# Graph network with two layer norms: the last stage moves two blocks per transfer

**Trace summary.** One profiled execution on the slowest core, in us unless ns is written; L12 is line 12 of the kernel. 1 busy time (PEld: TensorE's weight loads), 2 busy tenths in 40 slices (PEclk: granted clock), 3 DMA queues, 4 the chain that ended last, 5 costly groups with the idle time before them and its releaser, 6 DMA issues.

```text
span 3380.3 us, 53082 instructions
## 1 busy us (share of the span) xinstructions
PE 2699.5 (80%) x12740; PEld 2119.3 (63%) x12740; DVE 1653.9 (49%) x6612; ACT 808.5 (24%) x2160; POOL 2534.7 (75%) x2070
## 2 busy tenths in 40 slices
PE   4888766778768999999997877777777777763998
PEld 2444444444446999999997766767667676662333
DVE  5555555555555555555554433323233232332998
ACT  2333433333342111111110000000000000001999
POOL 7777777777773777777778888888888888886443
PEclk8656777766775555555555877777776777775999
DMA  5555455555556777777776544444444444433997
GB/s 153 152 157 151 150 150 156 151 157 149 150 151 155 150 150 150 150 148 152 149 149 132 125 99 105 96 102 102 96 105 97 102 101 98 105 70 81 292 296 255
DMA packets 410401, 476.77 MB, mean 141 GB/s; under 512 B 164243, under 2 KB 258288, under 8 KB 410356
## 3 DMA queue, kind: packets, MB, share of 16 engines
q1 hardware_dynamic: 216484, 311.65, 31.8%
q0 software_dynamic: 150528, 61.61, 17.5%
q10 hardware_dynamic: 43344, 103.04, 8.0%
HBM read 298.30 MB, written 180.49 MB: 142 GB/s over the span
## 4 chain that ended last, share of the span: by engine, by line
POOL 45%; PE 28%; issue 20%; DMA 4%; DVE 3%; ACT 1%; POOLq 0%; ACTq 0%; SPq 0%; DVEq 0%
POOL early L397 23%; POOL ax L404 15%; PE pQ L981 10%; POOL hd L420 7%; PE pB L946 5%; PE pM L972 5%; DMA ax<-sums,addi_b 3%; PE pT L960 2%; DVE late L828 1%; PE pQ L1004 1%; PE pT L1006 1%; PE pT L1004 1%; PE pT L1007 1%; PE pQ L1006 1%; PE pQ L1007 1%
## 5 line engine op out<-in xcount | busy, mean ns | idle before, releaser
L397 POOL DMA_INDIRECT early<-in_x,gidx x784 | 773.0, 986 | 241.9 <-issue 238.5
L404 POOL DMA_INDIRECT axe<-sums,addi_a x392 | 614.6, 1568 | 201.3 <-issue 127.3
L404 POOL DMA_INDIRECT ax<-sums,addi_b x392 | 623.7, 1591 | 125.8 <-issue 118.6
L972 PE MATMUL pM<-vals,early 128*128 128x64 f32 x1960 | 339.7, 350 | 326.8 <-ACT sums L527 326.8
L972 PEld LDWEIGHTS pM<-vals,early 128*128 128x128 f32 x1960 | 325.6, 261 | 347.3 <-issue 347.3
L950 PE MATMUL pB<-ident,early 128*64 128x128 f32 x3136 | 498.9, 335 | 19.9 <-DMA early<-axe 19.9
L950 PEld LDWEIGHTS pB<-ident,early 128*64 128x64 f32 x3136 | 475.5, 177 | 30.2 <-issue 20.0
L420 POOL DMA_INDIRECT hd<-hring,sput x392 | 394.4, 1006 | 119.5 <-issue 112.5
L776 DVE SCALAR_TENSOR_TENSOR early<-srow,scolf,upto 128x128 f32<-128x128 int32 (+3 forms) x392 | 200.2, 548 | 529.0 <-PE pM L972 526.7
L527 ACT ACTIVATE sums<-pM 128x256 f32<-128x256 f32 x196 | 75.1, 383 | 1351.4 <-DMA ax<-sums,addi_b 1181.0
L759 DVE TENSOR_TENSOR_SCAN run<-keep,run,pB 64x512 f32<-64x512 f32 x194 | 246.0, 1268 | 259.0 <-PE pB L950 257.5
(11 more groups left out here) (119 smaller groups left out, 3629.3 us busy)
## 6 DMA issues: line engine op xcount, KB each, us to landing
srow<-in_src_row SPq DMA_DIRECT2D x294, 256.0 KB, 3.8
early<-axe SPq DMA_DIRECT2D x392, 128.0 KB
axe<-zero ACTq DMA_DIRECT2D x96, 512.0 KB
ax<-zero ACTq DMA_DIRECT2D x98, 256.0 KB
late<-in_xt SPq DMA_DIRECT2D x98, 256.0 KB, 3.8
keep<-nf_row SPq DMA_DIRECT2D x196, 128.0 KB, 3.2
hring<-hrow SPq DMA_DIRECT2D x196, 128.0 KB, 2.2
hd<-late SPq DMA_DIRECT2D x98, 256.0 KB, 2.1
```

What stands on the lines that cost most here:

```text
L397: nc.gpsimd.indirect_dma_start(rows[:, r, g, :], None, x, at(gidx[:, b * 2 * G + g:b * 2 * G + g + 1])).then_inc(p1_gath[r], 16)
L404: nc.gpsimd.indirect_dma_start(table_, at(addi[ph][:, col:col + 1]), sums[:, b % 2, g, :], None, compute_op=ALU.add).then_inc(into, 16)
L972: ins = nc.tensor.matmul(half(pM, q)[:, i * D:(i + 1) * D], lhs, vals[:, q, j * D:(j + 1) * D], start=(j == i), stop=(j == js[-1]))
```

**Old kernel.**

| what | value |
| --- | --- |
| time, median of three | 3380.76 us |
| profiled execution: its own time, its span | 3382.09 us, 3380.3 us |
| PE, PEld busy over the span | 80%, 63% |
| DVE, ACT, POOL busy over the span | 49%, 24%, 75% |
| HBM rate over the span | 142 GB/s |
| queue of SyncE (q1) | 311.65 MB, 31.8% of 16 engines |
| queue of ScalarE (q10) | 103.04 MB, 8.0% of 16 engines |

**Computes.**

```python
# x: (100000, 64) fp32; src, dst: 50000 edges, sorted by dst; edge_weight: (50000,)
h = layernorm(x + L0(x))          # edge MLP, segment max, x @ W_res + b_res
def L1(x, alpha, vals, rows, cols):
    alph = clip(sigmoid(alpha), 1e-07, 1 - 1e-07)
    ax = segment_sum(vals[:, None] * x[cols], rows)
    ax = alph * segment_sum(vals[:, None] * ax[cols], rows)
    f = nan_to_num(ax - x)
    return clip(f, -10.0, 10.0)
out = layernorm(h + L1(h, alpha, edge_weight, src, dst))
```

**Modification.** Loads of node rows, loads of sums and stores of the result are each made for an even block and the odd one behind it in one transfer of 512 KB. A pair is loaded where the odd block of the pair before it in the same buffers is through (block b-3 for the even block b), and both blocks wait for the even block's semaphore. A pair is stored when its odd block's result is done, and the results of the next pair in those buffers wait for that store.

```diff
--- before.py
+++ after.py
@@ -352,7 +352,8 @@
             over(sp, NB, feed_b)
 
             def load_h(b, r):
-                sp.dma_start(fh[:, r, :].rearrange("p (c d) -> p c d", c=CH), h_rows[:, ds(b * CH, CH), :]).then_inc(f_in[r], 16)
+                sp.dma_start(fh[:, r:r + 2, :].rearrange("p q (c d) -> p q c d", c=CH),
+                             h_rows[:, ds(b * CH, 2 * CH), :].rearrange("p (q c) d -> p q c d", q=2)).then_inc(f_in[r], 16)
 
             for r in range(RING):
                 sp.wait_ge(a["hout"][r], 16 * turns(r))
@@ -360,15 +361,18 @@
             sp.wait_ge(bb["sums"], NB)
 
             def load(b, r, k):
+                if r % 2:
+                    return
                 if isinstance(b, int) and b == 0:
-                    for n in range(RING):
+                    for n in range(0, RING, 2):
                         load_h(n, n)
                     sp.wait_ge(b_sc, 64 * NB)
                 elif not (isinstance(b, int) and b < RING):
-                    sp.wait_ge(f_diff, done(b - RING))
-                    sp.wait_ge(f_first, done(b - RING))
+                    sp.wait_ge(f_diff, done(b - RING + 1))
+                    sp.wait_ge(f_first, done(b - RING + 1))
                     load_h(b, r)
-                sp.dma_start(fa[:, r, :].rearrange("p (c d) -> p c d", c=CH), ax2_rows[:, ds(b * CH, CH), :]).then_inc(f_in[r], 16)
+                sp.dma_start(fa[:, r:r + 2, :].rearrange("p q (c d) -> p q c d", c=CH),
+                             ax2_rows[:, ds(b * CH, 2 * CH), :].rearrange("p (q c) d -> p q c d", q=2)).then_inc(f_in[r], 16)
             over(sp, NB, load)
 
         @block.gpsimd
@@ -434,7 +438,7 @@
                     add("b", b, g, ax2, b_sc)
 
             def difference(b, r, k):
-                pool.wait_ge(f_in[r], 32 * (k + 1))
+                pool.wait_ge(f_in[r - r % 2], 32 * (k + 1))
                 after(pool, f_clip, done(b - 2))
                 nc.gpsimd.tensor_tensor(fv[:, r % 2, :], fa[:, r, :], fh[:, r, :], ALU.subtract).then_inc(f_diff, 1)
             over(pool, NB, difference)
@@ -551,15 +555,18 @@
 
             def result(b, r, k):
                 act.wait_ge(f_scale, done(b))
-                after(act, f_out[r], 16 * k)
+                after(act, f_out[r - r % 2], 16 * k)
                 for c in range(CH):
                     ins = nc.scalar.activation(fo[:, r, c * D:(c + 1) * D], pR[r][:, c * D:(c + 1) * D], ACT.Identity,
                                                scale=fscale[:, r, 1, c:c + 1], bias=fscale[:, r, 2, c:c + 1])
                 ins.then_inc(f_done, 1)
 
             def store_out(b, r):
+                if r % 2 == 0:
+                    return
                 act.wait_ge(f_done, done(b))
-                act.dma_start(out_rows[:, ds(b * CH, CH), :], fo[:, r, :].rearrange("p (c d) -> p c d", c=CH)).then_inc(f_out[r], 16)
+                act.dma_start(out_rows[:, ds((b - 1) * CH, 2 * CH), :].rearrange("p (q c) d -> p q c d", q=2),
+                              fo[:, r - 1:r + 1, :].rearrange("p q (c d) -> p q c d", c=CH)).then_inc(f_out[r - 1], 16)
 
             def last(b, r, k):
                 peeled = b if isinstance(b, int) else NB
@@ -573,8 +580,8 @@
             result(NB - 1, (NB - 1) % RING, (NB - 1) // RING)
             for b in (NB - 2, NB - 1):
                 store_out(b, b % RING)
-            for r in range(RING):
-                act.wait_ge(f_out[r], 16 * ((NB - r + RING - 1) // RING))
+            for r in range(0, RING, 2):
+                act.wait_ge(f_out[r], 16 * turns(r))
 
         @block.vector
         def _(dve):
@@ -999,7 +1006,7 @@
             pe.wait_ge(a_hd, NB)
 
             def add_parts(b, r, k):
-                hold(f_in[r], 32 * (k + 1))
+                hold(f_in[r - r % 2], 32 * (k + 1))
                 hold(f_done, done(b - RING))
                 nc.tensor.matmul(pR[r], ident[:, :], fh[:, r, :], start=True, stop=False).then_inc(f_first, 1)
                 hold(f_clip, done(b))
```

**Effect.** Run time went up by 0.9%.

With the change the kernel takes 3411.81 us, the median of four runs (3408.57 to 3415.64), against 3381.69 us for the kernel before beside it: a ratio of 1.009 with a 95% interval of 1.0073 to 1.0108, 30 us more. The profiled execution has a span of 3408.7 us.

A forecast was written before the change was run, and what follows sets the result against it. It took TensorE, VectorE and ScalarE as nearly full, and later loads as closing a four-block loop: +23 us, plus about 1 us for first load and last store, giving 3404 us, range 3382 to 3440; slower by over 0.2% 0.72.

The forecast's parts named there:

- fewer issues save nothing: Last stage, three engines nearly full: removing all ScalarE idle gives about 5 us of some 260; fewer SyncE issues save nothing.
- the lead of the data: Loads of block b wait for the first matmul of b-3 instead of b-4, so block b loses a whole period.
- a loop: Last stage, four blocks take 5.73 us plus a landing of 5.8 us: 2.88 us a block, +23 us over 96 blocks.
- The landing: Sums' load from issue until its data are in: median 4.4 us before, taken as 5.8 us with 512 KB more ahead.
- From the subtraction to the clip: GpSimd's subtraction of a block until VectorE's clip of it: 1.27 us of the 5.73 us.
- The size, 23 us for the loop: Last stage: 2.88 us a block, 0.24 us more than before, times 96 blocks gives +23 us.
- The period of before: One block of the last stage before the change: 2.64 us, from 91 matmuls in 40 us, six to a block.
- The stores of a pair land just in time: Result stores of 512 KB: 3.9 us plus 0.8 to 1.6, buffer wanted after 5.2 us; may add a little.
- The way to the other side: Longer packets land the pair within 4.8 us, the loop never closes: 3378 us; no chance of its own given.

**Why the direction and the size came out nearly right, and the reason only in part.**

The prediction said 3404 us, slower, in a range of 3382 to 3440; measured were 3411.8 us. The main cause of the outcome is one that its sum did not have: **subtractions on GpSimd that start when late data land, instead of close behind VectorE's clip, run over VectorE's shift or clip, and hold that instruction until they end.** (The clips are two instructions over a block's 512 values per partition, the shift one over 8 values that makes the additive term of the scaled result.) In 240 us of the changed kernel 81 shifts took 459 ns on average instead of 134, and with the clips VectorE lost some 33 us, 0.41 us a block; in the kernel before it lost 0.04 us. A block went from 2.67 to 3.00 us (90 and 81 first clips in those 240 us), and the difference, 0.325 us, times 96 blocks is 31 us; VectorE's own idle time, 7.4 us of the 240 before and 3.9 after, took up most of the rest.

Point by point:

- *TensorE, VectorE and ScalarE are nearly full, so fewer issues save nothing.* Right. With eight buffers, so that the 512 KB loads came in good time, the kernel took 3381.4 us, a ratio to the kernel before of 0.9999 (0.9989 to 1.0008); the kernel before with only its stores made for two blocks gave 0.9994 (0.9984 to 1.0003).
- *A pair's loads start one block later than before, which takes away the lead of the data.* Right, and it is the trigger in the changed kernel. With four loads of 256 KB at the pair's time the kernel took 3406.6 us, nearly as long as with 512 KB; with eight buffers the loss was gone.
- *From the first product of one block over the load that it releases, the subtraction and the clip to the first product four blocks on there is a loop, and it takes 5.73 us plus a landing of 5.8, which is 2.88 us a block and 23 us in all.* The loop is there, but two of its terms were wrong. In the changed kernel the five steps (to the issue of the sums' load, to the subtraction, to the clip, to its product, to the first product four blocks on) took 1.74 + 5.05 + 2.28 + 1.05 + 1.86 = 11.98 us, the mean of 39 pairs, four times the 3.00 us of a block. The landing was put too long: its median is 4.9 us, and (5.73 + 4.9) / 4 is 2.66 us, no more than the 2.67 of before.
- *From the subtraction to the clip takes 1.27 us, the subtraction's own length; the shift was not in the sum.* This step failed, and it is the one that made the loss: it took 2.28 us, since VectorE sat in a shift or clip that the pair's second subtraction held. Every instruction of VectorE was taken at its undisturbed length, though the trace of before already had shifts of up to 0.65 us, each under a subtraction. The run that settles it left all transfers of the change in place and made the odd block's subtraction wait for the even block's clip: 3382.1 us, ratio 1.0005 (0.9996 to 1.0015), with loads that landed in 4.8 us. Its loop took 1.69 + 4.88 + 1.43 + 1.03 + 1.74 = 10.77 us, the mean of 42 pairs; of the 1.21 us that the wait took out, 0.85 are in this step. So late data by themselves leave the blocks nearly at their old pace.
- *The size, 23 us for the loop.* Partly luck: a wait for the data put 0.75 us too long (5.8 in place of 5.05) stood in for a hold of 1.0 us that was left out. The period of before was read as 2.64 us, too, where it is 2.67.
- *The stores of a pair land just in time.* Right in effect and too careful in size: 2.8 us in place of 4.7 to 5.5.
- *The way to the other side: longer packets, a landing within 4.8 us, 3378 us.* The landing came almost that early (4.9 us), and the time still rose: the condition was nearly met, and it was not enough.

The reverse test agrees. In the kernel before, with every transfer of the old size and released by the old block, the even block's subtraction was made to wait for the odd block's data: 3401.4 us against 3376.5 us, ratio 1.0074 (1.0057 to 1.009), the shift at 418 ns on average. Subtractions that start late, with no change to the transfers, make 25 us.

Why the subtractions do little harm in the kernel before is a matter of a few tenths of a microsecond, not of a wait that keeps them in place. In both kernels the shift begins 1.76 us (median) behind the end of the second clip, so a subtraction of 1.27 us is clear of it only if it starts within 0.5 us of that end. With eight buffers every subtraction started within 0.15 us of it, and no shift was held. In the kernel before, most waited last for their data all the same (3140 to 3380 us; us in total, times, longest us; L439 subtracts, L854 is the second clip):

```profile
POOL late L439 <- DMA late<-ax: 78.0, 50, 2.2
POOL late L439 <- DVE late L854: 41.4, 35, 1.5
```

But the data came hardly later than the clip: the median start was 0.24 us behind it, and 11 of 90 shifts were held. In the changed kernel the median start was 1.9 us behind it. No line of either kernel had been written to keep this order.

The Trainium skill, "SBUF — State Buffer", section "Who interferes with whom", says that a VectorE instruction with two inputs in SBUF contends with a GpSimd instruction that reads SBUF, and one of `tensor_scalar` in a two-port mode as well, under an exclusive lock held for the whole instruction. By that rule the shift (two inputs in SBUF) and perhaps the clips must wait, and the statistics from PSUM must not. The trace agrees for the shift: 1.05 us in place of 0.13, ending 0.02 us behind the subtraction; and for the statistics, at 211 ns on average in the changed kernel and 218 before; 204 of 640 in the changed kernel began under a subtraction and took 211 ns, the others 210. Which mode the clips ran in no run here shows, only that they were held as well (1.47 us in place of 0.42).

One thing stays open. Loads for two blocks with single stores took 3404.6 us, 7 us less than the whole change; stores for two blocks in the kernel before cost nothing, and the two intervals overlap, so this may be noise, or it may come from the loads, whose sums landed in 4.5 us there instead of 4.9.

**What to carry to other kernels.**

When a change moves the moment at which data land, look not only at who waits for them but at which instructions will now run at the same time: here an engine with half its time to spare took 30 us from a full one by working at the wrong moment. Look for instructions whose longest time is many times their median (131/134/647 ns in the kernel before), and for the engine that was running then. Where two engines disturb each other, tie the one with time to spare to the end of the instruction behind which it fits; one such wait gave back all that larger transfers had cost.

**What the runs showed of the hardware.**

A VectorE instruction of 0.13 us over eight elements per partition took up to 1.23 us under a GpSimd subtraction that had begun before it, while the statistics read from PSUM ran on at their usual length.

It goes the other way, too. In the run with loads of four transfers of 256 KB, two subtractions that usually take 2.5 us took 3.22 us. The first of them had begun just before VectorE's clips, and took 1.99 us where 1.27 is usual, while both clips kept to their 0.42 us (L444 subtracts, L861 is the first clip). Which of two that begin within 0.1 us of each other is held, no run settles.

```profile
3236.35 3.22 POOL L444 TENSOR_TENSOR late<-late 128x512 f32<-128x512 f32 x2 [2.39 <-DMA late<-ax]
...
3236.47 0.42 DVE L861 TENSOR_SCALAR late<-late 128x512 f32<-128x512 f32 x1
```

Runs of 4 KB in place of 2 KB per partition made the same traffic cheaper for the DMA engines. In the changed kernel with the extra wait, 294 GB/s went through at a DMA share of 0.83, where the kernel before needed 0.91 for the same rate; the stage gained nothing from it:

```profile
3160.00:3200.00 40.00, 39.94 (x89) 14.87 (x89) 38.89 (x295) 38.80 (x134) 18.98 (x15) 1.00 0.83 294
```

This may be part of why 512 KB landed only 0.5 us behind 256 KB, where the rate of before, 323 GB/s at a full share, had given 1.6 us. Lighter traffic is not the reason: with the extra wait the traffic was as heavy as before, and the sums landed in 4.8 us. No run changed the length of the runs alone.
